# The edge stage's compared numbers stored twice, side by side

**Profile.** How to read it: one execution, slowest core, us unless ns; L and a number is a source line. 1 busy time by engine, 2 the same in 40 slices (tenths; PEclk the granted TensorE clock), 3 DMA queues, 4 the chain that set the end, 5 groups by cost and what they waited for, 6 DMA issues and landing times. The chain is left out here.

```text
span 2050.7 us, 38311 instructions
## 1 busy us (share of the span) xinstructions
PE 938.9 (46%) x13313; PEld 731.9 (36%) x13313; DVE 1410.4 (69%) x2954; ACT 478.6 (23%) x957; POOL 1010.9 (49%) x889
## 2 busy tenths in 40 slices
PE   1223222488888435548963443444434444344200
PEld 1222212366666335532223333343333343334200
DVE  6998999889988488861134655666556665566698
ACT  1222311254554224324431111111111111111110
POOL 0244554466665300000017777777777777777100
PEclk9995555576666557769985555555555555555555
DMA  6000000111111510101000011000000000010000
GB/s 134 10 22 17 24 23 22 39 42 40 42 39 40 126 4 0 41 10 12 0 2 11 11 11 12 10 11 10 12 10 11 10 11 11 11 12 10 4 21 20
DMA packets 113591, 46.59 MB, mean 23 GB/s; under 512 B 92503, under 2 KB 108591, under 8 KB 112802
## 3 DMA queue, kind: packets, MB, share of 16 engines
q0 software_dynamic: 27712, 20.51, 5.6%
q1 hardware_dynamic: 83666, 21.85, 5.6%
q10 hardware_dynamic: 2064, 2.10, 0.5%
HBM read 28.98 MB, written 15.89 MB: 22 GB/s over the span
## 5 line engine op out<-in xcount | busy, mean ns | idle before, releaser
L283 POOL DMA_INDIRECT edges_rows<-table,edges_src x576 | 653.7, 1135 | 178.8 <-issue 175.2
L183 DVE TENSOR_TENSOR sorting_keys<-sorting_keys 128x1024 f32<-128x1024 f32 (+1 forms) x392 | 372.0, 989 | 20.7 <-ACT sorting_keys L264 18.8
L675 POOL DMA_INDIRECT y_rows<-mixture_yt,mixture_xin x143 | 182.8, 1278 | 130.6 <-ACT mixture_yt L890 84.3
L670 POOL DMA_INDIRECT x_rows<-mixture_sent,mixture_slot x128 | 158.8, 1241 | 155.9 <-DVE mixture_slot L732 117.4
L1815 ACT ACTIVATE edges_hotT<-edges_hot_ps 128x1024 bf16<-128x1024 bf16 x74 | 71.7, 1021 | 665.0 <-PE edges_hot_ps L1848 665.0
L1753 DVE TENSOR_TENSOR edges_raw<-edges_rows,edges_side 128x64 f32<-128x64 f32 x36 | 8.0, 221 | 282.6 <-DMA edges_rows<-table,edges_src 282.6
L994 PE MATMUL mixture_bank<-mixture_xT,sorting_w_part 128*128 128x128 bf16 x858 | 118.7, 262 | 48.1 <-DVE mixture_hidden L817 28.6
L1886 PE MATMUL edges_score_bank<-all_ident,edges_score 128*64 128x128 f32 x36 | 14.1, 393 | 261.1 <-DVE edges_score L1755 261.1
L1643 POOL IOTA edges_part_i<- 128x64 int32 x1 | 0.2, 181 | 238.6 <-SPq L1534 238.6
L994 PEld LDWEIGHTS mixture_bank<-mixture_xT,sorting_w_part 128*128 x858 | 86.0, 107 | 83.6 <-issue 74.9
L1342 PE MATMUL convolve_turned<-all_ident,convolve_parts 128*128 128x128 f32 x256 | 51.1, 383 | 113.8 <-DVE convolve_parts L398 113.8
(11 more groups left out here) (379 smaller groups left out, 2557.9 us busy)
## 6 DMA issues: line engine op xcount, KB each, us to landing
edges_rows<-table,edges_src POOLq DMA_INDIRECT x576, 2.4
mixture_xin<-x_rows SPq DMA_DIRECT2D x143, 49.0 KB, 1.8
all_eo<-y_rows SPq DMA_DIRECT2D x16, 256.0 KB, 4.0
y_rows<-mixture_yt,mixture_xin POOLq DMA_INDIRECT x143
sorting_w<-in_L_ffn_w_dram SPq DMA_DIRECT2D x4, 512.0 KB, 8.8
x_rows<-mixture_sent,mixture_slot POOLq DMA_INDIRECT x128, 2.3
out_dram<-all_x_sb SPq DMA_DIRECT2D x8, 256.0 KB
constants_src_i<-in_L_ffn_edge_index_dram SPq DMA_DIRECT2D x1, 1024.0 KB, 4.8
```

The lines of the kernel that those rows point to most:

```text
L183: self.st.mark(dve.tensor_tensor(target[half], source[0], source[1], (ALU.min, ALU.max)[half]))
L283: pool.indirect_dma_start(to, None, rows, where).then_inc(done, 16)
L670: pool.indirect_dma_start(x_rows, bass.IndirectOffsetOnAxis(ap=slot[g % 2][:, c, t:t + 1], axis=0), now[c][:, t, :], None).then_inc(scatte ...
L675: pool.indirect_dma_start(y_rows, bass.IndirectOffsetOnAxis(ap=xin[j % XB][:, ROWX - 2:ROWX - 1].bitcast(U32), axis=0), yt[j % YB][:, :], ...
```

**Old kernel.**

- Time, median of 3: 2055.55 us
- Time of the profiled execution: 2052.51 us
- Its span: 2050.7 us
- VectorE (DVE) busy: 1410.4 us, 69%
- GpSimd (POOL) busy: 1010.9 us, 49%
- TensorE matmul (PE) busy: 938.9 us, 46%
- ScalarE (ACT) busy: 478.6 us, 23%
- First and last row gather of the edge stage start at: 1068.2 and 1907.4 us

**Reference program.**

```python
h = (x_flat @ W_gat).reshape(M, HEADS, NUM_EXPERTS)
a_src = (h * att_src).sum(-1)
a_dst = (h * att_dst).sum(-1)
e = leaky_relu(a_src[src] + a_dst[dst], negative_slope=0.2)
e_max = segment_max(e, dst, num_segments=M)
ee = exp(e - e_max[dst])
denom = segment_sum(ee, dst, num_segments=M)
alpha = ee / (denom[dst] + 1e-16)
agg = segment_sum(h[src] * alpha[:, :, None], dst, num_segments=M)
```

**Patch.** The three tiles of numbers that the 0/1 matrices are compared with (`local16`, `last_n16`, `last_b16`) get a last dimension of two, and hold every number twice. They are written so by the same three instructions, once in a turn. The three compares read them, and the tile of the numbers 0 to 127, through patterns whose innermost dimension is a run of two neighbouring 16-bit values; the matrices that come out are the same. The order of the instructions and their number stay.

```diff
--- before.py
+++ after.py
@@ -1549,11 +1549,11 @@
         src = a.sb("src", [P, T], I32)
         field_t = a.sb("field_t", [P, P], I32)
         local = a.sb("local", [P, T])
-        local16 = a.sb("local16", [P, T], BF16)
+        local16 = a.sb("local16", [P, T, 2], BF16)
         last_n = a.sb("last_n", [P, T], I32)
-        last_n16 = a.sb("last_n16", [P, T], BF16)
+        last_n16 = a.sb("last_n16", [P, T, 2], BF16)
         last_b = a.sb("last_b", [P, T], I32)
-        last_b16 = a.sb("last_b16", [P, T], BF16)
+        last_b16 = a.sb("last_b16", [P, T, 2], BF16)
         field_r = a.sb("field_r", [T, P], I32)
         flags = a.sb("flags", [T, P + 1], BF16)
         rows = a.sb("rows", [P, T, ROW])
@@ -1695,9 +1695,9 @@
                 st.mark(dve.tensor_tensor(local[:, :], field_t[:, 0:T], block_f[:, :], ALU.subtract))
                 st.mark(dve.tensor_scalar(last_n[:, :], field_t[:, T:2 * T], P - 1, None, ALU.bitwise_and))
                 st.link(dve.tensor_scalar(last_b[:, :], field_t[:, T:2 * T], 7, None, ALU.logical_shift_right))
-                st.mark(dve.tensor_scalar(local16[:, :], local[:, :], 255.0, None, ALU.min))
-                st.mark(dve.tensor_copy(last_n16[:, :], last_n[:, :]))
-                st.link(dve.tensor_scalar(last_b16[:, :], last_b[:, :], float(T), 255.0, ALU.subtract, ALU.min))
+                st.mark(dve.tensor_scalar(local16[:, :, :], per_channel(local[:, :], 2), 255.0, None, ALU.min))
+                st.mark(dve.tensor_copy(last_n16[:, :, :], per_channel(last_n[:, :], 2)))
+                st.link(dve.tensor_scalar(last_b16[:, :, :], per_channel(last_b[:, :], 2), float(T), 255.0, ALU.subtract, ALU.min))
 
             def place_flags(st):
 
@@ -1714,15 +1714,20 @@
                 st.link(dve.tensor_scalar(starts.at_f[:, :], starts.at_f[:, :], float(E), None, ALU.min))
                 dve.tensor_copy(at_i[:, :], starts.at_f[:, :]).then_inc(at_ready, 1)
 
+            def equal_to(to, numbers, n, which):
+
+
+                return dve.tensor_tensor(to[:, :, :].rearrange("p t (n two) -> p t n two", two=2),
+                                         numbers[:, 0:n].rearrange("p (n two) -> p n two", two=2).unsqueeze(1)
+                                         .to_broadcast([P, GB, n // 2, 2]),
+                                         which.unsqueeze(2).to_broadcast([P, GB, n // 2, 2]), ALU.is_equal)
+
             def one_hot(g):
-                dve.tensor_tensor(hot[g][:, :, :], node16[:, :].unsqueeze(1).to_broadcast([P, GB, P]),
-                                  per_channel(local16[:, tiles(g)], P), ALU.is_equal).then_inc(hot_ready, 1)
+                equal_to(hot[g], node16, P, local16[:, tiles(g), :]).then_inc(hot_ready, 1)
 
             def one_hot_last(st, g):
-                st.mark(dve.tensor_tensor(hot_last[g % 2][:, :, :], node16[:, :].unsqueeze(1).to_broadcast([P, GB, P]),
-                                          per_channel(last_n16[:, tiles(g)], P), ALU.is_equal))
-                dve.tensor_tensor(hot_block[g % 2][:, :, :], node16[:, 0:T].unsqueeze(1).to_broadcast([P, GB, T]),
-                                  per_channel(last_b16[:, tiles(g)], T), ALU.is_equal).then_inc(last_ready, 1)
+                st.mark(equal_to(hot_last[g % 2], node16, P, last_n16[:, tiles(g), :]))
+                equal_to(hot_block[g % 2], node16, T, last_b16[:, tiles(g), :]).then_inc(last_ready, 1)
 
             dve.wait_ge(keys_turned, 1)
             place_sources(st, slice(0, LAST * GB), src_ready[0])
```

**Forecast.** GpSimd's row gathers were taken to bound the edge stage. From about 2056 us, 61 us of shorter holds (72 at 0.85 us) and 3 us at head and tail gave 1991 us, range 1970 to 2012 us.

**Outcome.** Faster: a run takes 3.9% less time than it did.

The kernel with the change takes 1973.76 us (median of 4, 1972.29 to 1977.44) against 2055.93 us before (median of 4, 2052.54 to 2056.61). The ratio is 0.9606, with a 95% interval from 0.9589 to 0.9623: about 82 us less.

What follows compares the result with a forecast made beforehand.

Steps and rivals of the forecast that it cites:

- Who sets the pace: Edge stage: GpSimd's 576 row gathers, busy 653.7 us, set the pace; VectorE work removed there is worth nothing by itself.
- What holds a gather: Edge stage: a gather is held until the long compare is over, about 1.55 us for each 128x2048 compare, 112 us altogether.
- The compare's new length: VectorE's 128x2048 compares: two 16-bit values a cycle, so about 1.22 us in place of 2.28 us.
- The size of the saving: Gathers of the edge stage: 0.85 us less for each of 72 holds, 61 us.
- Head and tail, 3 us: Head and tail of the edge stage, where VectorE is exposed: 3 us more saved.

**Why the prediction was right, and where a term was mis-sized.**

The main cause of the 82 us is that the compares let go of GpSimd's gathers sooner. The 576 gathers were busy 653.7 us before and 577.5 us after, 76.2 us less, and the time from the first gather's start to the last one's got shorter by the same 76.2 us. An undisturbed gather takes 0.944 us; what one takes beyond that is called its hold below. The holds came to 110.1 us before and 33.7 us after.

- **Who sets the pace: right.** It was said that the gathers pace the edge stage and that VectorE work is worth nothing by itself there. VectorE waited 282.6 us for rows before and 280.5 us after. With the work that VectorE had saved given back as one-input reductions, about 2.7 us a group, the kernel took 2001.15 us, 56 us under the 2056.93 us of the kernel before, run beside it; most of what came back of the gain was again in the gathers (602.4 us busy), since the added reductions moved the compares against them. A 2.28 us reduction put into each group's idle time cost nothing (1971.38 us).
- **What holds a gather: right.** It was said that a gather is held until a long compare is over. A two-input f32 operation of 2.28 us in VectorE's idle time made the next gather take 1.90 us and the kernel 2003.93 us; a one-input reduction of the same length in the same place left it at 0.95 us. The Trainium skill, SBUF — State Buffer, "Who interferes with whom", states that a VectorE instruction with two SBUF inputs contends with a GpSimd instruction that reads SBUF, and that a reduction never does on trn2; these two runs agree, with 0.95 us and 0 us of hold. The runs narrow the forecast's step in two ways. An operation of two inputs of which one lies in PSUM (TensorE's result memory) held nothing, where one of the same length and output with both in SBUF held a gather by 0.12 us. And a gather is held only by an operation that began before it did: one that began 0.05 us behind a gather's start left it at 0.94 us.
- **The compare's new length: right.** 1.22 us was forecast for 128x2048, and 1.22 us came. With the pairs read at a step of 0, and all else kept, it was 2.28 us again and the kernel took 2060.69 us. The Trainium skill, VectorE: DVE Perf Modes, "What auto-detection actually checks", asks for 16-bit tensors with step ±1, and both runs agree with it; here the run of step 1 is two values long.
- **The size of the saving: mis-sized.** The step that failed was "I take 0.85 us for each of 72 holds, 61 us". It took a shift of the gathers against the compares only as a reason why holds shrink by less than the 1.06 us that a compare gets shorter. The holds behind `hot` did fall by 0.88 us each (48.0 to 16.3 us in total over 36 groups), but those behind `hot_last` fell by 1.64 us (62.0 to 3.0 us). A hold is the compare's end less the moment at which the next gather comes to it (0.12 us behind that gather's start), so the compare's place between two gathers counts beside its length. A shorter `hot` also makes `hot_last` start 0.6 us earlier in the gathers' rhythm, just behind a gather's beginning, and the next gather comes to it only 1.13 us later, when a 1.21 us compare is all but over: 0.08 us of hold. With `hot` alone made fast, `hot_last` kept its 2.28 us and yet its holds fell from 1.72 to 1.15 us; that kernel took 2002.07 us. With `hot` alone left slow, the holds of `hot_last` fell from 1.72 to 0.68 us, and the kernel took 2028.08 us.
- **Left out of the sum:** the same shift brought much shorter operations into the gathers' way. 128x320 f32 operations of two inputs, 0.49 us long, held nothing before, and 12.6 us after. The two errors together, 31.7 + 59.0 from the compares less 12.6 us and some 1.7 us of smaller holds, give the 76.4 us by which the holds fell, against 61 us forecast. That the time lies in the stated range is in part luck: without the 12.6 us of new holds it would have been about 1961 us (an estimate, 1973.76 - 12.6), below the 1970 us at which the range began.
- **Head and tail, 3 us:** about 2 us came off the tail. The part ahead of the first gather varies from run to run by more (the first gather starts between 1065.3 and 1071.5 us in eight traces), and that is part of why the medians differ by 82 us and the two profiled spans by 75 us. The rest of those 7 us was not traced.

**What to carry to other kernels.**

When GpSimd issues the gathers that pace a stage, look at the longest of its instructions beside VectorE's timeline: those that end a fixed time (here 0.82 us) behind a VectorE operation with two SBUF inputs are held by it, and shortening that operation, or doing the work as a reduction of one input, is worth more than VectorE's own idle time suggests. For a compare against a repeated 16-bit number, storing the number twice and reading it in pairs with a step of 1 nearly halved the compare (2.28 to 1.22 us for 128x2048, 1.22 to 0.68 us for 128x1024). Price such a change on the timeline, by the end of the operation against the start of the next gather, and not as length times count: the place between two gathers decided between holds of 0.08 us (the changed kernel) and 0.58 us (the same with reductions added between the compares) for the same 1.2 us compare.

**What was not expected of the hardware.**

- The hold also works the other way, for casts, and by their place. The second 128x64 cast of `now_parts` takes 195 ns on average before and 418 ns after. Before, it began 0.14 us into a gather and was not disturbed; after, it begins 0.56 us into one and ends with it: the one of 1505.63 us in the trace after takes 0.43 us and ends at 1506.06, with the gather of 1505.07 us (0.98 us). The third cast went the other way: 332 ns before, 0.63 us into a gather, and 217 ns after, 0.01 us into one. The fast 128x2048 compares never lengthened (1212 to 1218 ns on average in every kernel that has them).

```profile
L1637 DVE CAST edges_now_parts<-edges_left 128x64 bf16<-128x64 f32 x36 | 15.0, 418 | 1.2
```

- Even two-input operations of 0.49 us hold a gather, by 0.12 and 0.24 us, when they began before it and are still running 0.12 us into it. In the kernel with reductions between the compares another such operation began 0.04 us behind a gather's start, in 35 groups, and held none:

```profile
1104.47 0.94 POOL L283 DMA_INDIRECT edges_rows<-table,edges_src  x1 [0.30 <-issue]
1104.51 0.49 DVE L1809 TENSOR_TENSOR edges_term<-edges_rows,edges_weight 128x320 f32<-128x320 f32 x1
```

- When one two-input operation follows another at once (`hot_block` behind `hot_last`), the waiting gather gets in between them: it ends 0.82 us behind the first, not behind the second. The gather of 1522.03 us in the trace before ended at 1524.72, and `hot_last` at 1523.90, while `hot_block` ran from 1523.82 to 1525.04.
